# A layer of 32 experts: counts between other matmuls, the shared part added on GpSimd, norms in overlapped pairs, twelve buffers for fetched rows

**Profile.** The page is one execution under the profiler, slowest core; times in us unless marked ns, Lnnn a source line. Parts: engine busy times, 40 slices in busy tenths (PEclk is TensorE's granted clock), DMA queues, the critical chain, the costliest instruction groups (busy, mean ns, idle before and its releaser), DMA issues. The chain is left out here.

```text
span 1052.8 us, 13195 instructions
## 1 busy us (share of the span) xinstructions
PE 819.4 (78%) x3469; PEld 557.3 (53%) x3469; DVE 687.5 (65%) x1586; ACT 405.1 (38%) x978; POOL 413.7 (39%) x346
## 2 busy tenths in 40 slices
PE   7695877707880876865975879899989999999950
PEld 2353333202330664633543665578878888888830
DVE  4897598999899755757697574564325333336676
ACT  5463411321121445424002443245545555555531
POOL 0530447464656400120156100677736400047763
PEclk9897988956996998979997988989989999999985
DMA  7000000000020051000997191368758755578843
GB/s 263 1 1 15 1 0 1 1 0 0 0 81 0 31 162 58 1 0 1 330 409 313 39 403 76 117 211 258 250 176 254 229 163 163 163 208 261 242 134 110
DMA packets 88959, 134.89 MB, mean 128 GB/s; under 512 B 14104, under 2 KB 72280, under 8 KB 87610
## 3 DMA queue, kind: packets, MB, share of 16 engines
q1 hardware_dynamic: 51938, 83.66, 23.9%
q0 software_dynamic: 9216, 25.18, 7.7%
q10 hardware_dynamic: 27736, 25.22, 7.0%
HBM read 68.87 MB, written 65.14 MB: 127 GB/s over the span
## 5 line engine op out<-in xcount | busy, mean ns | idle before, releaser
L2113 PE MATMUL PS<-EW,ex_xgT 128*128 x756 | 197.8, 385 | 0.2 <-ACT ex_xgT L2179 0.2
L2352 DVE COPY IV<-PS 128x128 f32<-128x128 f32 x189 | 55.2, 292 | 175.0 <-PE PS L2120 170.9
L1991 POOL DMA_INDIRECT IV<-outputs,ex_row x96 | 92.8, 966 | 162.5 <-DMA outputs<-zeros 113.4
L2113 PEld LDWEIGHTS PS<-EW,ex_xgT 128*128 128x128 f32 x756 | 130.5, 193 | 11.3 <-issue 1.0
L1983 POOL DMA_INDIRECT sorted<-X,ex_row x96 | 97.4, 1015 | 86.9 <-DVE ex_row L2270 58.3
L2126 PE MATMUL PS<-EW,IV 128*128 x378 | 113.5, 383 | 0.0
L2179 ACT ACTIVATE ex_xgT<-PS 128x256 f32<-128x256 f32 x189 | 72.4, 383 | 95.1 <-ACT zeros L2191 82.5
L2191 ACT ACTIVATE zeros<-PS 128x256 f32<-128x256 f32 x189 | 72.4, 383 | 44.8 <-PE PS L2126 44.1
L2098 PE MATMUL PS<-ident,ex_xg 128*128 128x128 f32 x378 | 73.2, 276 | 3.1 <-DMA ex_xg<-sorted 3.1
L2098 PEld LDWEIGHTS PS<-ident,ex_xg 128*128 128x128 f32 x378 | 53.8, 143 | 22.5 <-DMA ex_xg<-sorted 3.5
L2126 PEld LDWEIGHTS PS<-EW,IV 128*128 128x128 f32 x378 | 57.5, 192 | 14.6 <-issue 0.7
(11 more groups left out here) (393 smaller groups left out, 1709.2 us busy)
## 6 DMA issues: line engine op xcount, KB each, us to landing
ex_xg<-sorted SPq DMA_DIRECT2D x189, 128.0 KB, 2.6
outputs<-zeros ACTq DMA_DIRECT2D x189, 128.0 KB
sorted<-zeros SPq DMA_DIRECT2D x2, 6656.0 KB, 40.5
EW<-in_experts SPq DMA_DIRECT2D x8, 1536.0 KB, 21.6
sorted<-zeros SPq DMA_DIRECT2D x1, 11776.0 KB, 48.3
XT<-in_xT SPq DMA_DIRECT2D x4, 512.0 KB, 8.7
X<-in_x SPq DMA_DIRECT2D x4, 512.0 KB, 5.5
out<-X SPq DMA_DIRECT2D x4, 512.0 KB, 2.9
```

The costliest lines, as they stand in the source:

```text
L1991: pool.indirect_dma_start(YG[:, n % GATHERS, :], None, m.outputs[b][:, :], bass.IndirectOffsetOnAxis(ap=row[:, i, k:k + 1], axis=0)).then_ ...
L2113: ins = t.matmul(m.PS[:, GB + j % 2, 0:D], XGT[:, j % 2, k, :], weights_of(j, k * D), start=k == 0, stop=k == KD - 1)
L2352: v.tensor_copy(HGT[:, j % 2, :], m.PS[:, 4 + j % 2, 0:P]).then_inc(hT_ready, 1)
```

**Old kernel.**

- median of 3 runs: 1054.8 us (1054.15 to 1055.68)
- the profiled execution: 1054.62 us, span 1052.8 us
- granted TensorE clock: 0.896
- PE busy: 819.4 us (78%)
- DVE busy: 687.5 us (65%)
- ACT busy: 405.1 us (38%)
- POOL busy: 413.7 us (39%)

**Computes.**

```python
scores = sigmoid(xf @ gate_weight.T)              # 2048 x 32
sfc = scores + e_score_correction_bias
# the best 4 of 8 groups by their maximum, then the best 6 experts in them
masked = where(smask, sfc, 0.0)
_, topk_idx = top_k(masked, 6)
tw = take_along_axis(scores, topk_idx, 1)
tw = tw / (tw.sum(-1, keepdims=True) + 1e-20) * 2.5
combine = zeros((T, 32)).at[arange(T)[:, None], topk_idx].add(tw)
def expert_step(acc, (gu, dn, c)):                # for each expert
    g = xf @ gu[:I].T; u = xf @ gu[I:].T
    return acc + c[:, None] * (silu(g) * u @ dn.T)
shared_out = (silu(xf @ shared_gate.T) * (xf @ shared_up.T)) @ shared_down.T
x = layernorm(x + routed + shared_out)
```

**Change tried.** Four things are moved or resized. Fetched rows get twelve buffers in place of eight, four of them in FW, and the adds in the loop go by another lag and rate. On TensorE the counts of the first batch stand behind the first gate product of the shared experts, those of the late batches ahead of the last down product, and VectorE's products stand elsewhere among the counts. GpSimd adds the shared part of groups 0, 1 and 3 to X after the first batch has been added. The norm of a unit is split into a first part (sum, statistics) and a second (reciprocal, shift), the parts of neighbouring units overlap, and ScalarE normalises both tiles of a unit.

```diff
-RING, STORES, GATHERS, LAG = 6, 4, 8, 9
+RING, STORES, GATHERS, LAG = 6, 4, 12, 10
...
-        YG = iv[:, 0:GATHERS * D].rearrange("p (b n) -> p b n", b=GATHERS)
+        yg = lambda n: fw[:, n % GATHERS * D:(n % GATHERS + 1) * D] if n % GATHERS < 4 else iv[:, (n % GATHERS - 4) * D:(n % GATHERS - 3) * D]
...
                 pool.wait_ge(shares_set, 1)
+                pool.wait_ge(added, 2 * len(EARLIER))
                 bring_batch(0)
                 for b in range(2, LAST + 1):
                     spread_batch(b)
+                for b, (lo, hi) in enumerate(BATCHES):
+                    pool.wait_ge(spread[b], 16 * TOP_E * (hi - lo))
+                pool.wait_ge(taken, pairs_until(0))
+                for g in EARLIER:
+                    for i in range(2):
+                        x = m.X[:, 4 * g + 2 * i:4 * g + 2 * i + 2, :].rearrange("p i d -> p (i d)")
+                        pool.tensor_tensor(x, x, m.XT[:, i, g * BANK:(g + 1) * BANK], ALU.add).then_inc(based, 1)
                 for b in range(1, LAST + 1):
                     bring_batch(b)
...
                 gate_up(0, EARLIER[0], 0)
-                gate_up(1, EARLIER[0], 1)
                 t.wait_ge(narrowed, 3)
                 t.wait_ge(m.ones_set, 1)
                 positions(EARLY)
+                gate_up(1, EARLIER[0], 1)
+                owners_of(EARLY)
                 gate_up(2, EARLIER[1], 0)
-                owners_of(EARLY)
                 gate_up(3, EARLIER[1], 1)
                 down(0)
                 gate_up(4, EARLIER[2], 0)
                 gate_up(5, EARLIER[2], 1)
                 down(1)
+                positions(LATE)
                 down(2)
-                positions(LATE)
                 owners_of(LATE)
...
-                for u in range(UNITS):
-                    norm_root(a, m, s, u)
-                    norm_second(a, m, s, u)
+                for u in range(UNITS + 1):
+                    if u < UNITS:
+                        norm_root(a, m, s, u)
+                    if u >= 1:
+                        norm_second(a, m, s, u - 1)
+                        x = m.X[:, 2 * u - 2, :]
+                        a.activation(x, x, ACT.Identity, bias=s.shift[:, u - 1, 0:1], scale=s.rstd[:, u - 1, 0:1]).then_inc(s.normed_first, 1)
...
                     if late:
                         multiply_shared(4)
-                        multiply_shared(5)
                     v.tensor_tensor(MASK[:, of, :], rest[:, of, 0:EXPERTS], masked[:, of, 0:EXPERTS], ALU.not_equal).then_inc(masks, 1)
...
                 route(*BATCHES[0])
-                multiply_shared(0)
                 count_tiles(0)
                 places(0)
                 own_tiles(0)
+                multiply_shared(0)
+                own_offsets(0)
                 multiply_shared(1)
-                own_offsets(0)
                 route(BATCHES[1][0], TILES)
+                multiply_shared(5)
...
-                    return min(pairs_until(b), since + max(0, (j - FIRST[b + 1] - LAG) * 5 // 4))
+                    return min(pairs_until(b), since + max(0, (j - FIRST[b + 1] - LAG) * 4 // 3))
...
                         shares(j)
+                        if done == pairs_until(0) < due(j):
+                            v.wait_ge(based, 2 * len(EARLIER))
                         while done < due(j):
...
-                def finish_unit(u):
-                    x, g = m.X[:, 2 * u:2 * u + 2, :], u // 2
-                    if g in LATER:
+                def begin_unit(u):
+                    if u // 2 in LATER:
                         v.wait_ge(down_done, 2 * len(EARLIER) + u % 2 + 1)
-                        shared = m.PS[:, 4 + u % 2, :]
-                    else:
-                        shared = m.XT[:, u % 2, g * BANK:(g + 1) * BANK]
-                    v.tensor_tensor(x, shared.rearrange("p (i d) -> p i d", i=2), x, ALU.add).then_inc(s.summed, 1)
-                    v.wait_ge(s.summed, u + 1)
+                        x = m.X[:, 2 * u:2 * u + 2, :]
+                        dve.chain(v.tensor_tensor(x, m.PS[:, 4 + u % 2, :].rearrange("p (i d) -> p i d", i=2), x, ALU.add))
                     norm_sum(v, dve, m, s, u, None)
+
+                def end_unit(u):
                     norm_scale(v, dve, s, u)
-                    norm_first(v, m, s, u)
...
-                finish_unit(0)
+                begin_unit(0)
+                begin_unit(1)
+                end_unit(0)
                 for h in range(SHARED):
                     multiply_shared(SHARED * len(EARLIER) + h)
-                    finish_unit(1 + h)
-                finish_unit(3)
+                    begin_unit(2 + h)
+                    end_unit(1 + h)
                 for n in range(pairs_until(LAST - 1), len(pairs)):
                     b, i, k = pairs[n]
                     take(n)
                     if k == TOP_E - 1:
                         if i == BATCHES[LAST][0]:
-                            finish_unit(4)
-                            finish_unit(5)
+                            end_unit(3)
+                            begin_unit(4)
+                            begin_unit(5)
+                            end_unit(4)
+                            end_unit(5)
                         if i % 2:
                             v.wait_ge(taken, n + 1)
-                            finish_unit(i // 2)
+                            begin_unit(i // 2)
+                            end_unit(i // 2)
```

More of the change, by code:

```diff
@@ L1951, in experts @@
         fetched = [sem(f"fetched{r}") for r in range(GATHERS)]
-        taken = sem("taken")
+        taken, based = sem("taken"), sem("based")
         x_turned, x_ready, gated, silued, h_ready, h_turned, hT_ready, downed, y_ready = (sem(f"tile_{n}") for n in (
@@ L1990, in bring_back @@
                         pool.wait_ge(taken, n - GATHERS + 1)
-                    pool.indirect_dma_start(YG[:, n % GATHERS, :], None, m.outputs[b][:, :],
+                    pool.indirect_dma_start(yg(n), None, m.outputs[b][:, :],
                                             bass.IndirectOffsetOnAxis(ap=row[:, i, k:k + 1], axis=0)).then_inc(fetched[n % GATHERS], 16)
@@ L2359, in take @@
                         v.wait_ge(taken, n if b == LAST else n - (BATCHES[b][1] - BATCHES[b][0]) + 1)
-                    v.scalar_tensor_tensor(m.X[:, i, :], YG[:, n % GATHERS, :], share[:, i, k:k + 1], m.X[:, i, :],
+                    v.scalar_tensor_tensor(m.X[:, i, :], yg(n), share[:, i, k:k + 1], m.X[:, i, :],
                                            ALU.mult, ALU.add).then_inc(taken, 1)
```

**Outcome.** Change in run time: -1.7%.

The kernel after took 1036.09 us (median of four runs, 1034.72 to 1038.75) against 1054.57 us before in the same comparison: a ratio of 0.9826, 95% interval 0.9805 to 0.9848, 18.5 us less. The profiled execution took 1034.72 us, the fastest of the four; its span is 1032.9 us, 19.9 us less than before. Granted clock 0.909, TensorE busy 815.7 us, VectorE 679.1, ScalarE 408.1, GpSimd 423.2.

What follows compares the result with a forecast made beforehand. The prediction took GpSimd's scatters to set the time ahead of the loop, and fetches through eight buffers to pace VectorE behind it until 1013.4 us. Sum: 1054.8 - 4.4 - 11.6 = 1038.8, say 1039 us, range 1033 to 1045.

Steps and rivals of the forecast that it cites:

- Scatters, first middle tile and loop end 4.4 us earlier: Ahead of the tile loop: counts placed before the last shared down product bring all three 4.4 us earlier.
- TensorE's stall at the change of batch stays: At the first middle tile: TensorE still stands waiting for scattered rows, 3.09 us before the change.
- GpSimd has time for six additions within the loop: In the tile loop: GpSimd gains six additions of about 1.47 us each, while it would be idle.
- Fewer waits for fetches with twelve buffers and ten adds left, the middle batch done about 5 us earlier: Behind the loop: with twelve buffers and ten adds left, the middle batch is done some 5 us earlier.
- Six times 0.69 us for the additions: Behind the loop: each of six units sheds its 0.69 us addition on VectorE.
- Eight units shed the normalisation and part of the wait for the root, about 1.2 us each: Behind the loop: eight units shed VectorE's normalisation and part of the wait for ScalarE's root, about 1.2 us each.
- 0.6 at the end: At the very end of the kernel: ScalarE's second normalisation adds 0.6 us.
- 11.6 us in all behind the loop: Behind the loop: the whole stretch falls from 50 us to 38 to 39 us, 11.6 us less.
- The strongest way to the other side: In the loop: adds outrun fetches, VectorE and TensorE wait, 19 us given back, about 1058 us; chance of slower 0.04.

**Why the prediction was right in its mechanisms, and which of its sizes were not.**

It said 1039 us in a range of 1033 to 1045; measured were 1036.09 us, 18.5 us less by the medians taken together. The main cause of the outcome is the stretch behind the tile loop: VectorE sets its end, and its busy time there fell from 33.69 to 24.56 us and its waits for fetched rows from 6.5 to 1.5 us, so that the stretch fell from 49.4 to 36.5 us. The second cause, about 4.5 us, is that the counts of the late batches stand ahead of a product of 3.7 us.

**Scatters, first middle tile and loop end 4.4 us earlier, since the counts no longer wait for the last down product.** Right. From the first shared gate product on, the first scatter of the middle batch came 4.43 us earlier, the first middle tile 4.26 us, the end of the loop 4.75 us. The product (3.69 us) and TensorE's wait ahead of it (0.78 us) make 4.47 us. With the old order alone put back the scatter came 4.43 us later again, and the end of the loop 5.1 us.

**TensorE's stall at the change of batch stays.** Right: 3.20 us after, 3.09 before. From the first middle scatter to the first middle tile it takes 83.7 to 84.4 us in all eight kernels profiled, wherever the scatters start, and TensorE reached the end of the first batch 4.4 us earlier too.

**GpSimd has time for six additions within the loop.** Right, and they were shorter than forecast, 1.27 us each and not 1.47. The row of GpSimd in the loop (770 to 900 us) and VectorE's rows while it adds (821 to 830 us), in the kernel after:

```profile
L2020 POOL TENSOR_TENSOR X<-X,XT 128x512 f32<-128x512 f32 x6 | 7.4, 1270 | 2.4 <-DMA sorted<-X,ex_row 2.4
```

```profile
L2364 DVE COPY IV<-PS 128x128 f32<-128x128 f32 x6 | 1.8, 292 | 6.7 <-PE PS L2128 6.7
L2358 DVE TENSOR_TENSOR IV<-IV,PS 128x128 f32<-128x128 f32 x6 | 1.7, 288 | 0.0
```

VectorE's copy and product take 292 and 288 ns meanwhile, as they do in the rest of the loop (291 and 287 ns from 786 to 996 us), so the additions hold nothing up. The Trainium skill, page "SBUF — State Buffer", section "SBUF: two separate sides", says that the two engines lock one pair of ports against each other, on VectorE's side when its instruction has two inputs in SBUF or runs in a mode with two ports; by that rule the trace agrees, as VectorE's product here has one input in SBUF and one in PSUM.

**Fewer waits for fetches with twelve buffers and ten adds left, the middle batch done about 5 us earlier.** Right in kind, a little high: it was done 5.6 us behind the loop and not 10.0, 4.4 us earlier. The forecast also had the last fetch of before wait for a freed buffer; by the trace the fetch ahead of it waited (issued at 1041.39 us), and the last followed 0.30 us behind that one. With eight buffers and the old lag and rate of the adds put back the stretch was 3.8 us longer, and with the new ones alone in the old kernel it was 4.2 us shorter. Nearly the same gain in a heavy and in a light surrounding suggests that this part stands by itself; about 1.1 us of it are two adds that the new lag and rate take into the loop. VectorE won 4.9 us of waiting for rows, and then stood 1.9 us more before the first root: it comes to it at once when the middle batch is done early, but ScalarE must first finish the shared Silu, which waits for TensorE's products, and load its table. This was done 9.2 us behind the end of the loop before (at 1012.59 us) and after (at 1005.59 us) alike.

**Six times 0.69 us for the additions.** Too high: taken off VectorE they were worth 2.6 us and not 4.1, because two of them lay where VectorE has to wait for that first root anyway.

**Eight units shed the normalisation and part of the wait for the root, about 1.2 us each.** Too high: both together were worth 5.2 us, not the 9 that eight times 1.2 less 0.6 at the end make. The trace of the kernel before had the size, over the stretch behind the loop (the normalisations on VectorE; its waits for the root are 2.9 us in eight, as the list of waits before has them):

```profile
L309 DVE TENSOR_SCALAR X<-X,ln_rstd,ln_shift 128x256 f32<-128x256 f32 x8 | 3.3, 416 | 0.3
```

A unit has 0.42 us of the one and 0.36 us of the other, 0.8 us and not 1.2; eight times that, 6.2 us, less the 0.9 us by which ScalarE's end grew, is 5.3. Putting one normalisation of each unit back on VectorE cost 1.9 us; the other 3.3 us are left for the overlap, which was not put back by itself. The move takes 3.5 us of work from VectorE (28.06 to 24.56 us busy), of which 0.9 us go into ScalarE's end, 0.4 us were the last normalisation, which ran beside ScalarE's and cost nothing, and 0.5 us come back as a wait between two of VectorE's adds. ScalarE's end grew by 0.9 us and not by the 0.6 forecast, since it takes up the seventh unit's two tiles only behind the root of the eighth: after that root it has four normalisations to make, while it stood 7.2 us before it.

**11.6 us in all behind the loop.** This is the step that missed, by 1.3 us: measured 12.9. The single terms of the forecast made about 18 us (5, 4.1 and 9). The forecast took 11.6 and named the first root as a reason, but gave no working for the 6.5 us between; each term was too large, and the allowance covered that, so that the sum came within 1.3 us is in part luck. The parts put back one at a time cost 3.8, 2.6 and 5.2 us; that this makes 11.6 again is chance. The further 1.3 us belong to no single part, are not far above what four single executions can differ by, and which pair of parts works together was not tried.

**The strongest way to the other side: the adds in the loop outrun the fetches.** It did not come: with the old rate and eight buffers put back the part from the first shared product to the end of the loop was 354.9 us, and 355.3 with the new, and in the loop from 786 us on VectorE never waited for a fetched row.

The rest of the difference is outside the change. Of the 19.9 us between the two profiled spans 2.25 lie ahead of the first changed instruction. The same work ended there between 641.1 and 643.4 us in the eight kernels profiled; a single execution is uncertain by that much, and the timed medians, 18.5 us apart, are the better measure. By them 0.9 us lie outside the two stretches that changed (4.75 and 12.9 us), so of the 2.5 us by which the forecast gain of 16.0 us fell short, 1.3 are the stretch behind the loop, 0.3 the part ahead of it and 0.9 neither.

**What to carry to other kernels.**

Find for each stretch the engine that sets its end, then add up its busy time and its waits there: what is taken from the busy time comes back in full only until the next wait that does not move, such as the first root behind a table load, which stood 9.2 us behind the loop before and after. Price a term by the row of before: the wait for the root was 0.36 us a unit. Where scatters or fetches of a fixed pace feed the main engine, moving their trigger ahead of a product gains that product's time to the end, even though the main engine goes on standing there. Put parts back one at a time: here the sum of the parts, 11.6 us, comes close to the whole of 12.9 and shows that none of them is idle.

**What the runs showed that was not expected.**

Moving the counts between the first two gate products, with a pause of TensorE of 0.67 us in them, did not slow the matmuls behind: eight matmuls ahead of the counts took 6.39 to 6.51 us in the five kernels with the new order, and the eight behind them 3.70 us, just as in the old order the eight behind a block of sixteen (9.84 to 9.87 us). The granted clock of the kernel after shows it: 0.56 over the first eight (of TensorE's two levels, 1.2 and 2.4 GHz, it began at the lower), then 1.00 in the pause and behind it.

```profile
641.13:647.64 6.51, 6.51 (x11) 2.57 (x11) 3.51 (x29) 1.81 (x4) 0.00 (x0) 0.56 0.00 0
647.64:648.91 1.27, 0.60 (x9) 0.39 (x8) 0.50 (x3) 0.60 (x1) 0.00 (x0) 1.00 0.00 0
```

At the start of the first batch it was otherwise. Before the change TensorE stood 2.78 us there for the last counts, and the granted clock was 0.50 in that pause and 0.52 in the 3.5 us behind it; the new order has the down product in that place and a clock of 1.00, and the first four expert products took 1.13 us and not 2.07. TensorE went through the first batch 1.3 us faster, but that only brought it earlier to the stall at the change of batch.

The wait for one root grew from 0.4 to 1.86 us when all that stood ahead of it got faster. It is the only place behind the loop where VectorE stands over a microsecond in the kernel after, and what a faster Silu or an earlier table load would bring was not tried. Nor was normalising the seventh unit ahead of the eighth's root on ScalarE, which by the rows should give back most of the 0.9 us at the end, an estimate.
